# Scores of a cross attention from 32-row products, two row groups at a time

## The chip, the cores and the metric

The kernel runs on one core of a Trainium2 chip. The metric is the device time of one execution in microseconds, as the median of several runs.

## The reference

A Perceiver-like block works on 128 query rows (4 batches of 32 tokens, width 128) and a context of 4 x 512 rows: cross attention, self attention, a mixture of 8 experts, a second cross attention, a causal self attention, a second mixture. The change is in the second cross attention, with 16 heads of width 8:

```python
def _L1_xattn_ref(q, k, v, Wq, bq, Wk, bk, Wv, bv, Wo, bo):
    qh, kh, vh = proj(q, Wq, bq), proj(k, Wk, bk), proj(v, Wv, bv)   # (b, 16, s, 8)
    scores = jnp.einsum('bhqd,bhkd->bhqk', qh, kh) / np.sqrt(D_K).astype(np.float32)
    attn = jax.nn.softmax(scores, axis=-1)
    out = jnp.einsum('bhqk,bhkd->bhqd', attn, vh)
    out = out.transpose(0, 2, 1, 3).reshape(B, -1, N_HEAD * D_K)
    return jnp.einsum('bsi,oi->bso', out, Wo) + bo
...
x = x + _L1_xattn_ref(_layernorm(x, axis=-1), ctx_1024, ctx_1024, ...)
```

## The kernel before

All data stays in SBUF, all arithmetic is fp32, and each engine runs its own program with semaphores between them. The second cross attention is cut into 16 tiles: batch b of 4, head group j of 4; a tile is 128 rows (4 heads x 32 queries) by 512 keys and fills one PSUM bank. The queries are spread into `qbx`, where each head has its own 32 columns and zeros in the rows of all other heads, so that one product over all 128 rows gives a tile of scores. VectorE takes the negated row maximum of a tile, ScalarE the exponential with its row sum, TensorE transposes it in four blocks, VectorE (odd tiles) and ScalarE (even tiles) copy the transposed tile to SBUF, and `values` multiplies it with `vx` on four column groups. TensorE issues the scores two tiles ahead of the transposes; the scores of a tile wait for the exponential of the tile four before it, which held the same bank. VectorE also forms the normalisers (`norm`) and gathers the heads (`own_a`, `own_b`), once a batch. GpSimd spreads the queries of batches 1 to 3.

Of the kernel before, what the change touches and what calls it, by code (L numbers as in the profile page):

```python
# [20 lines left out]
ALU = mybir.AluOpType  # L21
ACT = mybir.ActivationFunctionType
AX = mybir.AxisListType.X

P = 128
B, L, D = 4, 32, 128
NCTX = 512
KC = NCTX // P
H, DH = 16, 8
NJ, HL = 4, 4  # L30
QW = D // NJ
# [9 lines left out]
SCH = float(DH) ** -0.5  # L41
# [11 lines left out]
K_MF = K_ID + P  # L53
# [2 lines left out]
K_IOTA = K_SEL + L  # L56
K_ALIBI = K_IOTA + E0N
K_MH = K_ALIBI + NJ * L
N_CONST = K_MH + H
MASKED = -1e30  # L60

# [4 lines left out]
def shape_constants():  # L67
    k = np.zeros((P, N_CONST), np.float32)
    p = np.arange(P)
    k[:, K_ID:K_ID + P] = np.eye(P)  # L70
    k[:, K_MF:K_MF + HL] = (p[:, None] // DH) % HL == np.arange(HL)
    k[:, K_MQ:K_MQ + NJ] = p[:, None] // QW == np.arange(NJ)
    k[:, K_SEL:K_SEL + L] = p[:, None] % L == np.arange(L)
    k[:, K_IOTA:K_IOTA + E0N] = np.arange(E0N)
    k[:, K_MH:K_MH + H] = (p[:, None] // DH == np.arange(H)) * np.float32(SCH)
    slopes = np.float32(2.0) ** (np.float32(-8.0) * np.arange(1, H + 1, dtype=np.float32) / np.float32(H))
    for j in range(NJ):
        for hl in range(HL):
            t = np.arange(L, dtype=np.float32)
            bias = slopes[j * HL + hl] * (t[None, :] - t[:, None])  # L80
            bias[t[None, :] > t[:, None]] = MASKED
            k[hl * L:(hl + 1) * L, K_ALIBI + j * L:K_ALIBI + (j + 1) * L] = bias
    return k

def build(nc, A, out):
    with ExitStack() as ctx:  # L87
# [8 lines left out]
        s = Sems()  # L96
# [3 lines left out]
        con = sb("con", [P, N_CONST])  # L100
# [9 lines left out]
        wab = sb("wab", [P, E0N, 2, F0])  # L110
# [6 lines left out]
        mask_q = con[:, K_MQ:K_MQ + NJ]  # L117
        sel = con[:, K_SEL:K_SEL + L]
        iota = con[:, K_IOTA:K_IOTA + E0N]
        alibi = con[:, K_ALIBI:K_ALIBI + NJ * L]  # L120
        mask_h = con[:, K_MH:K_MH + H]

        def cv(i):
            return col[:, i:i + 1]
# [4 lines left out]

        qbx = [wab[:, b // 2, b % 2].rearrange("p (h t) -> p h t", t=L) for b in range(B)]

        half = sb("half", [P, 1])
# [58 lines left out]
        kx = sb("kx", [P, B, NCTX])  # L194
# [59 lines left out]
        def bg_bank(u):  # L254

            return 2 + u % 2 if u < B else u - B

        block = ctx.enter_context(nc.Block())

# [24 lines left out]
        @block.gpsimd  # L285
        def _(g):
            g.memset(blank[:], 0.0).then_inc(s["blank"], 1)  # L287
            g.memset(half[:], -0.5).then_inc(s["half"], 1)
            g.memset(euler[:], float(np.e))
            for tile in (kb, vb):  # L290
                last = g.memset(tile[:], 0.0)
            last.then_inc(s["zeros"], 1)
            g.wait_ge(s["half"], 1)

            def rsqrt(k):
                g.wait_ge(s["var"], k + 1)
                g.tensor_tensor(rs[:, k:k + 1], ve[:, k:k + 1], half[:], ALU.pow).then_inc(s["rstd"], 1)  # L297

            rsqrt(0)
            rsqrt(1)  # L300
            rsqrt(2)
            rsqrt(3)
            g.wait_ge(s["tw_d"], 1)
            g.tensor_tensor(tw[:, 1:2], euler[:], tw[:, 0:1], ALU.pow).then_inc(s["tw_e"], 1)
            rsqrt(4)
            g.wait_ge(s["qxT"], 1)
            for b in range(1, B):
                g.tensor_tensor(qbx[b], qxT[:, b * L:(b + 1) * L].unsqueeze(1).broadcast_to([P, H, L]),
                                mask_h.unsqueeze(2).broadcast_to([P, H, L]), ALU.mult).then_inc(s["qbx"], 1)
            rsqrt(5)  # L310
            rsqrt(6)

# [2 lines left out]
        def _(v):  # L315
            steps = [0]

            def step():

                steps[0] += 1  # L320
                return steps[0]
# [250 lines left out]
            v.wait_ge(s["yN_turned"], 4)  # L572
            v.tensor_copy(yT[:], PS[:, 7, 0:P]).then_inc(s["yT"], 1)
            v.wait_ge(s["qx_mm"], 1)
            for h in (slice(0, HL), slice(HL, H)):
                n_heads = h.stop - h.start
                v.scalar_tensor_tensor(qbx[0][:, h], PS[:, 7, 0:L].unsqueeze(1).broadcast_to([P, n_heads, L]), cv(C_BQ1),
                                       mask_h[:, h].unsqueeze(2).broadcast_to([P, n_heads, L]),
                                       ALU.add, ALU.mult).then_inc(s["qbx0"], 1)
            v.tensor_scalar(qxT[:], PS[:, 7, 0:P], cv(C_BQ1), None, ALU.add).then_inc(s["qxT"], 1)  # L580

            def peak(n):
                v.wait_ge(s["sx_mm"], n + 1)
                v.tensor_reduce(nmx[:, n:n + 1], PS[:, n % NJ, :], AX, ALU.max, negate=True).then_inc(s["nmx"], 1)  # L584

            def turned(n):
                v.wait_ge(s["xe_turned"], n + 1)
                if n >= 2 * NJ:
                    v.wait_ge(s["ux_mm"], n // NJ - 1)
                w = slice(0, NCTX if n < B * NJ - 1 else NCTX // 2)  # L590
                v.tensor_copy(xeT[n % (2 * NJ)][:, w], PS[:, 5 if n < B * NJ - 1 else 0, w]).then_inc(s["xeT_odd"], 1)  # L591

            def norm(b):

                v.wait_ge(s["xe"], NJ * (b + 1))
                v.reciprocal(rx[:, b], smx[:, b * NJ:(b + 1) * NJ]).then_inc(s["v_step"], 1)
                v.wait_ge(s["v_step"], step())
                over_heads(rmx[:, b % 2], rx[:, b]).then_inc(s["rmx"], 1)

            def over_heads(dst, inv):  # L600

                return v.tensor_tensor(dst.rearrange("p (j h d) -> p j h d", j=NJ, h=HL),
                                       inv.unsqueeze(2).unsqueeze(3).broadcast_to([P, NJ, HL, DH]),
                                       mask_q.unsqueeze(1).unsqueeze(3).broadcast_to([P, NJ, HL, DH]), ALU.mult)

            def own_a(b):

# [13 lines left out]
                                ALU.add).then_inc(s["aTx"], 1)  # L621

            v.tensor_tensor(tz[:], xs[3][:], row[:, R_BO:R_BO + D], ALU.add).then_inc(s["x3b"], 1)
            for n in range(B * NJ):
                peak(n)
                if 3 <= n and n % 2:
                    turned(n - 2)
                for part, k in ((norm, 4), (own_a, 8), (own_b, 9)):
                    b = (n - k) // NJ
                    if (n - k) % NJ == 0 and 0 <= b < B - 1:  # L630
                        part(b)
            norm(B - 1)
            turned(B * NJ - 1)
            own_a(B - 2)
# [78 lines left out]
        def _(a):  # L713
# [74 lines left out]

            def ex_tile(n):  # L790
                a.wait_ge(s["nmx"], n + 1)
                if n >= 3:
                    a.wait_ge(s["xe_turned"], n - 2)
                a.activation(xe[:, n % 3], PS[:, n % NJ, :], ACT.Exp, bias=nmx[:, n:n + 1],  # L794
                             accum_out=smx[:, n:n + 1]).then_inc(s["xe"], 1)
# [41 lines left out]
        def _(t):  # L837
            def mm(o, lhsT, rhs, start=True, stop=True):
                return t.matmul(o, lhsT, rhs, start=start, stop=stop, skip_group_check=True)  # L839
# [221 lines left out]
            bg(2 * B * KC - piece[0])  # L1061
            t.wait_ge(s["acc"], E0N + 1)

            def score(n):
                b, j = divmod(n, NJ)
                if n < 2:
                    t.wait_ge(s["qbx0"], n + 1)
                if b and j == 0:
                    t.wait_ge(s["qbx"], b)
                if n < NJ:  # L1070
                    t.wait_ge(s["bg_out"], B + n + 1)
                else:
                    t.wait_ge(s["xe"], n - NJ + 1)
                mm(PS[:, j, :], qbx[b][:, j * HL:(j + 1) * HL].rearrange("p h t -> p (h t)"), kx[:, b]).then_inc(s["sx_mm"], 1)

            def copied(n):

# [14 lines left out]
            def values(b):  # L1092

                if b >= 2:
                    t.wait_ge(s["umx"], b - 1)
                t.wait_ge(s["rmx"], b + 1)
                last = t.transpose(PS[:, RX_BANK[b], P:2 * P], rmx[:, b % 2], ident)  # L1097
                if b == B - 1:
                    last.then_inc(s["rmx_turned"], 1)
                for n in range(NJ * b, NJ * (b + 1)):  # L1100
                    copied(n)
                for c in range(KC):
                    for j in range(NJ):
                        q = slice(j * QW, (j + 1) * QW)
                        last = mm(PS[q, 6 + b % 2, 0:P], vx[:, b, c, q], xeT[(NJ * b + j) % (2 * NJ)][:, c * P:(c + 1) * P],
                                  start=(c == 0), stop=(c == KC - 1))
                last.then_inc(s["ux_mm"], 1)

            score(0)
            score(1)  # L1110
            for n in range(B * NJ):
                if n + 2 < B * NJ:
                    score(n + 2)
                if n:
                    turn(n - 1)
                if (n - 5) % NJ == 0 and n >= 5:
                    values((n - 5) // NJ)
            turn(B * NJ - 1)
            values(B - 1)

            mm(PS[:, 5, 0:P], cv(C_BV1).broadcast_to([P, P]), w2[:, 3], stop=False)
# [129 lines left out]
```

## Time and profile before

| What | Value |
|---|---|
| median of 3 runs | 124.06 us (122.04 to 126.41) |
| the profiled execution: its time / its span | 122.61 us / 120.5 us |
| TensorE matmul busy | 110.3 us (92%) |
| VectorE busy | 70.6 us (59%) |
| ScalarE busy | 52.1 us (43%) |
| GpSimd busy | 9.3 us (8%) |
| stretch 64 to 91 us, matmul / VectorE / ScalarE busy | 26.60 / 19.72 / 17.34 us of 27.00 |
| granted TensorE clock in that stretch | 1.00 |

```text
span 120.5 us, 2600 instructions
## 1 busy us (share of the span) xinstructions
PE 110.3 (92%) x983; PEld 92.4 (77%) x983; DVE 70.6 (59%) x232; ACT 52.1 (43%) x136; POOL 9.3 (8%) x20
## 2 busy tenths in 40 slices
PE   6969978789879999999999999999989879899992
PEld 6948778679568999999994566575768758699991
DVE  0323665587841966645748583959785385554552
ACT  4005216677511533335259766574930564023220
POOL 6100001000020100000018200000001000100000
PEclk9999999999999999999999999999999999999999
DMA  2899999999995000000000000000000000000000
GB/s 86 259 397 412 290 415 415 434 416 443 434 395 217 5 0 3 0 0 5 0 3 0 0 0 0 0 5 0 0 5 0 0 0 5 0 0 0 0 8 22
DMA packets 3196, 14.08 MB, mean 117 GB/s; under 512 B 616, under 2 KB 1136, under 8 KB 2160
## 3 DMA queue, kind: packets, MB, share of 16 engines
q1 hardware_dynamic: 3184, 13.92, 29.6%
q8 instruction: 8, 0.13, 0.4%
q14 instruction: 4, 0.03, 0.1%
HBM read 13.85 MB, written 0.07 MB: 115 GB/s over the span
## 4 chain that ended last, share of the span: by engine, by line
PE 67%; issue 11%; DVE 9%; DMA 5%; ACT 2%; POOL 2%; SPq 1%; POOLq 0%; DVEq 0%; ACTq 0%
PE PS L839 59%; PE PS L1089 5%; DMA ctxT<-in_ctxT 5%; POOL rs L297 2%; PE PS L844 1%; ACT kb L729 1%; ACT vb L729 1%; PE PS L976 1%; ACT ex L763 1%; DVE um L439 1%; DVE yN L334 1%; DVE ctxT L591 1%; PE PS L1097 1%; DVE st L326 1%; POOLq L87 0%
## 5 line engine op out<-in xcount | busy, mean ns | idle before, releaser
L839 PE MATMUL PS<-blank 128*128 128x128 f32 x122 | 19.7, 303 | 1.0 <-POOL blank L287 1.0
L839 PEld LDWEIGHTS PS<-blank 128*128 128x128 f32 x122 | 17.7, 216 | 1.3 <-POOL blank L287 1.0
L839 PE MATMUL PS<-kx,wab 128*128 128x512 f32 x32 | 16.1, 602 | 0.0
L839 PE MATMUL PS<-yT,wab 128*128 128x128 f32 x128 | 15.8, 276 | 0.2 <-DVE yT L502 0.2
L787 ACT ACTIVATE sa<-PS,col 128x128 f32<-128x128 f32 x32 | 9.3, 368 | 15.3 <-PE PS L839 15.3
L839 PEld LDWEIGHTS PS<-yT,wab 128*128 128x128 f32 x128 | 14.9, 192 | 0.4 <-DVE yT L502 0.4
L1089 PEld LDWEIGHTS PS<-con,xe 128*128 128x128 f32 x64 | 7.8, 141 | 7.2 <-issue 5.4
L525 DVE SCALAR_TENSOR_TENSOR hT<-PS,col,sa 128x128 f32<-128x128 f32 x32 | 9.1, 344 | 6.7 <-ACT sa L787 3.7
L584 DVE TENSOR_REDUCE nmx<-PS 128x1 f32<-128x512 f32 x16 | 10.7, 683 | 0.8 <-PE PS L839 0.8
L794 ACT ACTIVATE xe<-PS,nmx 128x512 f32<-128x512 f32 x16 | 10.9, 685 | 0.6 <-DVE nmx L584 0.6
L297 POOL TENSOR_TENSOR rs<-ve,half 128x1 f32<-128x1 f32 x7 | 3.9, 551 | 85.6 <-DVE ve L330 71.8
L839 PE MATMUL PS<-yT,wgu 128*128 128x128 f32 x72 | 9.5, 278 | 0.2 <-DVE yT L676 0.2
L1089 PE MATMUL PS<-con,xe 128*128 128x128 f32 x64 | 9.4, 274 | 0.0
L839 PEld LDWEIGHTS PS<-yT,wgu 128*128 128x128 f32 x72 | 8.7, 192 | 0.4 <-DVE yT L676 0.4
L833 ACT ACTIVATE sa<-PS 128x256 f32<-128x256 f32 x9 | 3.5, 384 | 12.6 <-PE PS L839 12.6
L839 PE MATMUL PS<-wdn,hT 128*128 128x128 f32 x64 | 8.4, 277 | 0.0
L839 PEld LDWEIGHTS PS<-wdn,hT 128*128 128x128 f32 x64 | 7.7, 192 | 0.1
L839 PEld LDWEIGHTS PS<-kx,wab 128*128 128x128 f32 x32 | 5.1, 190 | 1.8 <-issue 1.6
L729 ACT ACTIVATE kb<-PS 32x128 f32<-32x128 f32 x12 | 3.2, 268 | 7.1 <-PE PS L839 7.0
L839 PE MATMUL PS<-wdo,hT 128*128 128x128 f32 x36 | 5.4, 278 | 0.0
L839 PE MATMUL PS<-ctxT,w 128*128 128x128 f32 x36 | 5.4, 291 | 0.0
L839 PEld LDWEIGHTS PS<-wdo,hT 128*128 128x128 f32 x36 | 4.7, 192 | 0.2 <-DVE hT L685 0.2
(195 smaller groups left out, 161.3 us busy)
## 6 DMA issues: line engine op xcount, KB each, us to landing
wab<-in_wab SPq DMA_DIRECT2D x4, 1024.0 KB, 16.0
wgu<-in_wgu SPq DMA_DIRECT2D x1, 2304.0 KB, 25.0
wdn<-in_wdn SPq DMA_DIRECT2D x4, 512.0 KB, 16.8
wdo<-in_wdo SPq DMA_DIRECT2D x1, 1152.0 KB, 26.7
ctxT<-in_ctxT SPq DMA_DIRECT2D x1, 1024.0 KB, 6.0
ctxN<-in_ctxN SPq DMA_DIRECT2D x1, 1024.0 KB, 8.4
w<-in_w SPq DMA_DIRECT2D x1, 512.0 KB, 9.3
w<-in_w SPq DMA_DIRECT2D x1, 384.0 KB, 6.4
```

Source lines behind the costliest of these rows:

```text
L297: g.tensor_tensor(rs[:, k:k + 1], ve[:, k:k + 1], half[:], ALU.pow).then_inc(s["rstd"], 1)
L326: v.bn_stats(st6[:, n, :], src[:]).then_inc(s["v_step"], 1)
L334: v.tensor_scalar(yN[:], src[:], mv[:, n, 0:1], rs[:, k:k + 1], ALU.subtract, ALU.mult).then_inc(s["yN"], 1)
L439: return v.tensor_tensor(dst.rearrange("p b (g d) -> p b g d", d=DH), u[:, :, 0:D].rearrange("p b (g d) -> p b g d", d=DH), norm.rearrange ...
L525: v.scalar_tensor_tensor(hT[:, e % 2, f], PS[:, ab_banks(e, f)[1], f * P:(f + 1) * P], cv(C_B1B + n), sa[:, n % 4], ALU.add, ALU.mult).the ...
L584: v.tensor_reduce(nmx[:, n:n + 1], PS[:, n % NJ, :], AX, ALU.max, negate=True).then_inc(s["nmx"], 1)
L729: last = a.activation(dst[r, :, q], src[r], ACT.Copy)
L787: a.activation(sa[:, n % 4], PS[:, ab_banks(e, f)[0], f * P:(f + 1) * P], ACT.Silu, bias=cv(C_B1A + n)).then_inc(s["sa"], 1)
L794: a.activation(xe[:, n % 3], PS[:, n % NJ, :], ACT.Exp, bias=nmx[:, n:n + 1], accum_out=smx[:, n:n + 1]).then_inc(s["xe"], 1)
L833: a.activation(sa1[:, n % 3], PS[:, n % 4, 0:256].rearrange("p (f t) -> p f t", f=FC1), ACT.Silu).then_inc(s["sa1"], 1)
L839: return t.matmul(o, lhsT, rhs, start=start, stop=stop, skip_group_check=True)
L1089: last = t.transpose(PS[:, bank, c * P:(c + 1) * P], xe[:, n % 3, c * P:(c + 1) * P], ident)
```

## The change

Queries are spread per head group only: `qbx` has for each batch 4 heads x 32 columns instead of 16 x 32, each row holding its value in the column block of its head within the group. A score tile is the product of the 32 rows of its head group alone. Tiles go in pairs: two products on two row groups, one maximum over the two banks, and a wait for the pair. The order of TensorE's work and of VectorE's work is given by pairs. The first three normalisers are multiplied out on GpSimd instead of VectorE.

```diff
-        qbx = [wab[:, b // 2, b % 2].rearrange("p (h t) -> p h t", t=L) for b in range(B)]
+        qbx = wab[:, 0, 0].rearrange("p (b h t) -> p b h t", b=B, h=HL)
+        NP = B * NJ // 2
...
             for b in range(1, B):
-                g.tensor_tensor(qbx[b], qxT[:, b * L:(b + 1) * L].unsqueeze(1).broadcast_to([P, H, L]),
-                                mask_h.unsqueeze(2).broadcast_to([P, H, L]), ALU.mult).then_inc(s["qbx"], 1)
+                g.tensor_tensor(qbx[:, b], qxT[:, b * L:(b + 1) * L].unsqueeze(1).broadcast_to([P, HL, L]),
+                                mask_h.unsqueeze(2).broadcast_to([P, HL, L]), ALU.mult).then_inc(s["qbx"], 1)
+            for b in range(B - 1):
+                g.wait_ge(s["rx"], b + 1)
+                if b >= 2:
+                    g.wait_ge(s["ux_mm"], b - 1)
+                over_heads(g, rmx[:, b % 2], rx[:, b]).then_inc(s["rmx"], 1)
...
-            for h in (slice(0, HL), slice(HL, H)):
-                n_heads = h.stop - h.start
-                v.scalar_tensor_tensor(qbx[0][:, h], PS[:, 7, 0:L].unsqueeze(1).broadcast_to([P, n_heads, L]), cv(C_BQ1),
-                                       mask_h[:, h].unsqueeze(2).broadcast_to([P, n_heads, L]),
-                                       ALU.add, ALU.mult).then_inc(s["qbx0"], 1)
+            v.scalar_tensor_tensor(qbx[:, 0], PS[:, 7, 0:L].unsqueeze(1).broadcast_to([P, HL, L]), cv(C_BQ1),
+                                   mask_h.unsqueeze(2).broadcast_to([P, HL, L]), ALU.add, ALU.mult).then_inc(s["qbx0"], 1)
...
-            def peak(n):
-                v.wait_ge(s["sx_mm"], n + 1)
-                v.tensor_reduce(nmx[:, n:n + 1], PS[:, n % NJ, :], AX, ALU.max, negate=True).then_inc(s["nmx"], 1)
+            def peak(p):
+                v.wait_ge(s["sx_mm"], 2 * p + 2)
+                v.tensor_reduce(nmx[:, 2 * p:2 * p + 2], PS[:, 2 * (p % 2):2 * (p % 2) + 2, :], AX, ALU.max,
+                                negate=True).then_inc(s["nmx"], 1)
...
-                v.reciprocal(rx[:, b], smx[:, b * NJ:(b + 1) * NJ]).then_inc(s["v_step"], 1)
-                v.wait_ge(s["v_step"], step())
-                over_heads(rmx[:, b % 2], rx[:, b]).then_inc(s["rmx"], 1)
+                v.reciprocal(rx[:, b], smx[:, b * NJ:(b + 1) * NJ]).then_inc(s["rx"], 1)
+                if b == B - 1:
+                    v.wait_ge(s["rx"], B)
+                    over_heads(v, rmx[:, b % 2], rx[:, b]).then_inc(s["rmx_last"], 1)
...
-            for n in range(B * NJ):
-                peak(n)
-                if 3 <= n and n % 2:
-                    turned(n - 2)
-                for part, k in ((norm, 4), (own_a, 8), (own_b, 9)):
-                    b = (n - k) // NJ
-                    if (n - k) % NJ == 0 and 0 <= b < B - 1:
-                        part(b)
+            for p in range(NP):
+                peak(p)
+                if p % 2 == 0 and p >= 2:
+                    norm(p // 2 - 1)
+                if p >= 1:
+                    turned(2 * p - 1)
+                if p % 2 == 0 and p >= 4:
+                    own_a(p // 2 - 2)
+                    own_b(p // 2 - 2)
...
-                a.wait_ge(s["nmx"], n + 1)
+                a.wait_ge(s["nmx"], n // 2 + 1)
...
-            def score(n):
-                b, j = divmod(n, NJ)
-                if n < 2:
-                    t.wait_ge(s["qbx0"], n + 1)
-                if b and j == 0:
+            def score(p):
+                b = p // 2
+                if p == 0:
+                    t.wait_ge(s["qbx0"], 1)
+                if b and p % 2 == 0:
                     t.wait_ge(s["qbx"], b)
-                if n < NJ:
-                    t.wait_ge(s["bg_out"], B + n + 1)
+                if p < 2:
+                    t.wait_ge(s["bg_out"], B + 2 * p + 2)
                 else:
-                    t.wait_ge(s["xe"], n - NJ + 1)
-                mm(PS[:, j, :], qbx[b][:, j * HL:(j + 1) * HL].rearrange("p h t -> p (h t)"), kx[:, b]).then_inc(s["sx_mm"], 1)
+                    t.wait_ge(s["xe"], 2 * p - 2)
+                for i in range(2):
+                    j = p % 2 * 2 + i
+                    q = slice(j * QW, (j + 1) * QW)
+                    mm(PS[:, j, :], qbx[q, b].rearrange("p h t -> p (h t)"), kx[q, b]).then_inc(s["sx_mm"], 1)
...
             score(0)
             score(1)
-            for n in range(B * NJ):
-                if n + 2 < B * NJ:
-                    score(n + 2)
-                if n:
-                    turn(n - 1)
-                if (n - 5) % NJ == 0 and n >= 5:
-                    values((n - 5) // NJ)
-            turn(B * NJ - 1)
+            for p in range(NP):
+                turn(2 * p)
+                if p + 2 < NP:
+                    score(p + 2)
+                turn(2 * p + 1)
+                if p % 2 == 0 and p >= 2:
+                    values(p // 2 - 1)
             values(B - 1)
```

## Rows read from the trace of the kernel before

**Rows 1.** Chain of waits, 61 to 91 us: start us, us, what, and how many.
```profile
71.08 0.86 PE PS L839 x2
71.94 0.44 PE PS L1089 x4
...
72.48 2.07 PE PS L839 x34
...
78.99 2.07 PE PS L839 x34
```

**Rows 2.** Timeline, two maxima back to back: start us, us, then the instruction.
```profile
85.16 1.27 DVE L584 TENSOR_REDUCE nmx<-PS 128x1 f32<-128x512 f32 x2
```

**Rows 3.** Groups by shape, 65 to 91 us: busy us, mean ns, idle before.
```profile
L591 DVE COPY ctxN<-PS 128x512 f32<-128x512 f32 x4 | 2.8, 689 | 2.9 <-PE PS L1089 2.9
...
L620 DVE TENSOR_REDUCE aTx<-umx 128x32 f32<-128x128 f32 x4 | 1.5, 377 | 0.1
L615 DVE TENSOR_TENSOR umx<-PS,rmT 128x128 f32<-128x128 f32 x4 | 1.2, 292 | 0.4 <-PE PS L839 0.2
```

More of the change, by code:

```diff
@@ L58 @@
 K_MH = K_ALIBI + NJ * L
-N_CONST = K_MH + H
+N_CONST = K_MH + HL
 MASKED = -1e30
@@ L74, in shape_constants @@
     k[:, K_IOTA:K_IOTA + E0N] = np.arange(E0N)
-    k[:, K_MH:K_MH + H] = (p[:, None] // DH == np.arange(H)) * np.float32(SCH)
+    k[:, K_MH:K_MH + HL] = k[:, K_MF:K_MF + HL] * np.float32(SCH)
     slopes = np.float32(2.0) ** (np.float32(-8.0) * np.arange(1, H + 1, dtype=np.float32) / np.float32(H))
@@ L120, in build @@
         alibi = con[:, K_ALIBI:K_ALIBI + NJ * L]
-        mask_h = con[:, K_MH:K_MH + H]
+        mask_h = con[:, K_MH:K_MH + HL]
         def cv(i):
@@ L256, in bg_bank, with over_heads @@
             return 2 + u % 2 if u < B else u - B
+        def over_heads(engine, dst, inv):
+            return engine.tensor_tensor(dst.rearrange("p (j h d) -> p j h d", j=NJ, h=HL),
+                                        inv.unsqueeze(2).unsqueeze(3).broadcast_to([P, NJ, HL, DH]),
+                                        mask_q.unsqueeze(1).unsqueeze(3).broadcast_to([P, NJ, HL, DH]), ALU.mult)
         block = ctx.enter_context(nc.Block())
@@ L595, in norm @@
                 v.wait_ge(s["xe"], NJ * (b + 1))
-                v.reciprocal(rx[:, b], smx[:, b * NJ:(b + 1) * NJ]).then_inc(s["v_step"], 1)
-                v.wait_ge(s["v_step"], step())
-                over_heads(rmx[:, b % 2], rx[:, b]).then_inc(s["rmx"], 1)
[L600 to L604, printed above, removed]
+                v.reciprocal(rx[:, b], smx[:, b * NJ:(b + 1) * NJ]).then_inc(s["rx"], 1)
+                if b == B - 1:
+                    v.wait_ge(s["rx"], B)
+                    over_heads(v, rmx[:, b % 2], rx[:, b]).then_inc(s["rmx_last"], 1)
             def own_a(b):
@@ L1095, in values @@
                     t.wait_ge(s["umx"], b - 1)
-                t.wait_ge(s["rmx"], b + 1)
+                t.wait_ge(s["rmx"] if b < B - 1 else s["rmx_last"], b + 1 if b < B - 1 else 1)
                 last = t.transpose(PS[:, RX_BANK[b], P:2 * P], rmx[:, b % 2], ident)
```

## The prediction

> Where the change acts, TensorE bounds the kernel: the chain of waits runs through it almost alone, four transposes in 0.44 us and then one score tile in 0.86 us, in strict turn, and one batch takes 78.99 - 72.48 = 6.51 us [rows 1].
>
> What is removed is TensorE time. A score tile becomes two passes over 32 rows instead of 128, with the same 512 columns, so alone it should last as long; the gain needs the two tiles of a pair to run side by side. That side-by-side work happens is seen in the value products: 32 passes of 128 columns on four column groups take 2.07 - 0.86 = 1.21 us, while four transposes of 128 columns take 0.44 us, so 32 in line would take 3.5 us [rows 1]. If pairs overlap fully, a batch costs TensorE 2 x 0.86 + 4 x 0.44 + 1.21 = 4.7 us; if only the second pass of one with the first of the other, 5.5 us.
>
> VectorE then becomes the equal limit. Two maxima back to back take 1.27 us now [rows 2] and the merged one should take much the same. A batch needs 2 x 1.27, two copies of 0.69, and small operations of about 1.2 us by estimate, the two of 0.29 and 0.38 among them [rows 3]: 5.1 us. The move of the normaliser to GpSimd takes 0.3 us out of that. Both engines run in order and wait for each other through four banks, so I take 5.6 us a batch, 0.9 us less than before, over four batches 3.6 us. The first exponential starts some 0.3 us later, behind a maximum over two banks, but the first transposes no longer stand behind four scores; I call that even.
>
> The strongest way to the other side: the two row groups do not overlap in fp32 and the merged steps only lengthen the loop from score to exponential, so a batch costs 7 us and the kernel takes 126 us.
>
> I predict 120.6 us, range 118.2 to 123.2; chances 0.68 faster by over 2%, 0.27 within 2%, 0.05 slower by over 2%.

## The result and the profile after

| | before | changed |
|---|---|---|
| median of 10 runs | 123.30 us (122.04 to 126.41) | 127.46 us (126.71 to 129.59) |
| ratio, 95% interval | | 1.038 (1.032 to 1.044) |
| profiled execution: time / span | 122.61 / 120.5 us | 126.43 / 124.6 us |
| mean granted TensorE clock | 1.00 | 0.959 |
| first score to the start of the last value products | 63.09 to 88.74: 25.65 us | 63.21 to 92.91: 29.70 us |

The kernel became slower by 3.8%. The medians are over all timed executions, while each ratio leaves out those over 1.5% above the fastest of the same kernel, so that it is not exactly the quotient of the medians. In the two profiled executions the stretch of the change grew by 4.05 us, the span by 4.1 us: all of that loss lies there.

The page of the changed kernel: busy times, then the rows of TensorE and of its clock in 40 slices of the span:
```profile
PE 110.6 (89%) x983; PEld 91.0 (73%) x983; DVE 68.8 (55%) x220; ACT 52.3 (42%) x136; POOL 8.6 (7%) x23
...
PE   6969888789969999999986999998769979899992
...
PEclk9999999999999999999999555899999999999999
```
The totals tell nothing: TensorE's busy time is the same as before (110.3 us). The row PEclk does: three slices at 5, which before was 9 throughout. Less work in the scores and a halved clock about cancel in the busy time.

Busy time by stretch, changed kernel (columns: stretch, its length, busy us of TensorE, of its weight loads, VectorE, ScalarE, GpSimd, each with its instructions; then the granted clock, the DMA share and GB/s):
```profile
64.00:68.00 4.00, 2.49 (x14) 1.01 (x12) 2.36 (x2) 3.47 (x7) 0.46 (x2) 1.00 0.00 0
68.00:72.00 4.00, 4.00 (x15) 1.85 (x14) 1.91 (x3) 2.77 (x8) 0.40 (x1) 0.59 0.00 0
...
68.75:78.95 10.20, 10.20 (x61) 5.72 (x59) 5.63 (x8) 4.47 (x12) 0.45 (x2) 0.50 0.01 2
78.95:89.00 10.05, 9.22 (x87) 5.52 (x90) 6.13 (x13) 6.52 (x16) 0.75 (x2) 1.00 0.00 0
```
TensorE is busy in 2.49 of the 4 us from 64 (before: 4.00). From 68.75 to 78.95 us the granted clock is 0.50 and TensorE is busy without a gap; then it is 1.00 again.

Timeline where the idle time lies (start, us, instruction, idle before it and what ended it), first the four scores of the kernel before, then the changed kernel:
```profile
63.09 3.65 PE L839 MATMUL PS<-kx,wab 128*128 128x512 f32 x8
```
```profile
63.21 1.88 PE L845 MATMUL PS<-kx,wab 32*128 32x512 f32 x8
...
64.41 2.36 DVE L593 TENSOR_REDUCE nmx<-PS 128x2 f32<-128x1024 f32 x2 [0.95 <-PE PS L845]
65.67 0.69 ACT L800 ACTIVATE xe<-PS,nmx 128x512 f32<-128x512 f32 x1 [0.45 <-DVE nmx L593]
...
66.50 0.66 PE L1098 MATMUL PS<-con,xe 128*128 128x128 f32 x4 [1.41 <-ACT xe L800]
```
The four first scores are done after 1.88 us; then TensorE has nothing until the first exponential, which stands behind a maximum over two banks. This pause of 1.41 us did not exist before, where the four 128-row scores took 3.65 us and the next work followed without a gap.

The chain of waits of the changed kernel (start, us, what):
```profile
69.92 2.00 PE PS L845 x4
71.92 1.90 PE PS L1098 x8
73.82 2.01 PE PS L845 x4
...
77.09 1.87 PE PS L845 x32
...
80.63 1.02 PE PS L1098 x8
...
81.69 1.13 PE PS L845 x4
82.82 0.59 PE PS L1098 x4
...
83.52 1.05 PE PS L845 x32
```
In answer to [rows 1]: at half clock a pair of scores takes 2.00 us, eight transposes 1.90 and the value products of a batch 1.87; at full clock a pair 1.13, eight transposes 1.02, the value products 1.05.

VectorE's groups by shape, 65 to 95 us of the changed kernel:
```profile
L593 DVE TENSOR_REDUCE nmx<-PS 128x2 f32<-128x1024 f32 x8 | 9.6, 1214 | 1.0 <-PE PS L845 1.0
...
L601 DVE COPY ctxN<-PS 128x512 f32<-128x512 f32 x4 | 2.8, 688 | 5.8 <-PE PS L1098 5.8
...
L625 DVE TENSOR_REDUCE aTx<-umx 128x32 f32<-128x128 f32 x4 | 1.5, 375 | 0.1
...
L620 DVE TENSOR_TENSOR umx<-PS,rmT 128x128 f32<-128x128 f32 x4 | 1.2, 291 | 0.4 <-PE PS L845 0.3
```
The merged maximum takes 1.21 us, little under the 1.27 us of two single ones [rows 2]; the copies and gathers are unchanged [rows 3], only the wait of these copies for the transposes grew, 2.9 to 5.8 us.

### The profile page after: what moved, and what is told of

It is laid out like the page before. It is cut to its first block, busy times and chain, and to the rows that moved or that the text cites. A ratio compares the mean times of both kernels' runs of the same rounds, so it can differ in the third digit from the quotient of the medians.

```text
span 124.6 us, 2591 instructions
## 1 busy us (share of the span) xinstructions
PE 110.6 (89%) x983; PEld 91.0 (73%) x983; DVE 68.8 (55%) x220; ACT 52.3 (42%) x136; POOL 8.6 (7%) x23
## 4 chain that ended last, share of the span: by engine, by line
PE 63%; issue 12%; DVE 10%; DMA 5%; ACT 3%; POOL 2%; SPq 1%; POOLq 0%; DVEq 0%; ACTq 0%
PE PS L845 53%; PE PS L1098 8%; DMA ctxT<-in_ctxT 5%; DVE nmx L593 2%; POOL rs L304 2%; PE PS L850 1%; ACT xe L800 1%; ACT kb L735 1%; ACT vb L735 1%; PE PS L982 1%; ACT ex L769 1%; DVE um L451 1%; DVE yN L346 1%; DVE st L338 0%; POOLq L87 0%
## 5 line engine op out<-in xcount | busy, mean ns | idle before, releaser
L845 PE MATMUL PS<-blank 128*128 128x128 f32 x122 | 19.0, 295 | 1.0 <-POOL blank L294 1.0
L845 PEld LDWEIGHTS PS<-blank 128*128 128x128 f32 x122 | 17.0, 209 | 1.3 <-POOL blank L294 1.0
L1098 PE MATMUL PS<-con,xe 128*128 128x128 f32 x64 | 11.5, 321 | 3.2 <-ACT xe L800 2.8
L845 PE MATMUL PS<-kx,wab 32*128 32x512 f32 x32 | 10.5, 762 | 0.2
L593 DVE TENSOR_REDUCE nmx<-PS 128x2 f32<-128x1024 f32 x8 | 9.6, 1214 | 1.0 <-PE PS L845 1.0
L601 DVE COPY ctxN<-PS 128x512 f32<-128x512 f32 x4 | 2.8, 688 | 5.8 <-PE PS L1098 5.8
L601 DVE COPY ctxT<-PS 128x512 f32<-128x512 f32 (+1 forms) x4 | 2.5, 622 | 4.7 <-PE PS L1098 4.7
```

Source lines behind the costliest of these rows:

```text
L593: v.tensor_reduce(nmx[:, 2 * p:2 * p + 2], PS[:, 2 * (p % 2):2 * (p % 2) + 2, :], AX, ALU.max, negate=True).then_inc(s["nmx"], 1)
L1098: last = t.transpose(PS[:, bank, c * P:(c + 1) * P], xe[:, n % 3, c * P:(c + 1) * P], ident)
```

## The experiments

Each was timed in interleaved rounds with the kernel before, whose median was 123.30 us beside the changed kernel, 122.66 us beside the next three of the table and 123.06 us beside the last three.

| what ran | median | ratio | granted clock in its executions |
|---|---|---|---|
| changed kernel | 127.46 | 1.038 | 0.933 to 0.959 in 12 |
| pause filled, 128-row work | 122.88 | 1.001 | 0.986 to 1.00 in 10 |
| kernel before with a pause | 124.70 | 1.014 | 1.00 in 3, 0.986 in 1 |
| changed, but 128-row scores | 126.28 | 1.034 | 1.00 in 4 |
| pause filled, 32-row work | 123.37 | 1.001 | 0.999 to 1.00 in 3, 0.946 in 1 |
| 32-row scores in the old order | 131.47 | none | 0.947 to 0.948 in 3, 1.00 in 1 |
| pause filled, single maxima | 121.34 | 0.986 | 0.998 to 1.00 in 4 |

### The pause filled

```diff
             score(0)
             score(1)
+            fill(5, 6)
             for p in range(NP):
```

> Six products of the blank tile (12 passes, about 1.3 us at 0.107 us each) go in between the second pair of scores and the first transposes, where TensorE has nothing for 1.40 us. They compute nothing that is used. Theory A, the pause: it is this idle stretch that takes the clock down to half 2.2 us after its end; then the granted clock stays at 1.00, the 10.2 us between 68.75 and 79 us shrink to 5 to 6 us, the span falls from 124.6 to about 119.5 to 120.5 us and the time to 121 to 122.5 us. Theory B, the 32-row products: the clock falls since a product over 32 rows counts for less work than one over 128; then it falls here too, at about the same place, and the time stays within 1 us of 127. Theory C, the clock is a bystander and the coarser pair order costs the time: the clock may stay at 1.00, but the time stays above 125 us.

Measured: 122.88 us, ratio 1.0014 (0.9975 to 1.0052); the clock was 1.00 in the profiled execution (span 121.6 us) and 0.986 or more in all ten. The same kernel with TensorE kept at work in the pause is 4.6 us faster than the changed one. Theory A holds, B falls in this form, and C falls as the explanation of the loss. But the time is at the upper edge of what A said: at full clock nothing is gained over the kernel before. From the first score to the start of the last value products it took 63.80 to 89.81, 26.01 us, against 25.65 before. Busy time in that stretch, the kernel before and then this one (columns as above):
```profile
63.09:88.74 25.65, 25.27 (x198) 15.40 (x197) 19.03 (x42) 18.03 (x43) 3.06 (x3) 1.00 0.00 1
```
```profile
63.80:89.81 26.01, 22.88 (x209) 13.59 (x209) 17.11 (x30) 18.26 (x43) 2.31 (x6) 1.00 0.00 1
```
TensorE idles 3.1 us of it instead of 0.4, though the first pause is filled. The filler and the transposes behind it, in the timeline:
```profile
65.62 1.60 PE L845 MATMUL PS<-blank 128*128 128x128 f32 x12
67.10 0.66 PE L1098 MATMUL PS<-con,xe 128*128 128x128 f32 x4
```
The transposes start 1.48 us after the filler; expected were about 1.3 us for its twelve passes, at 0.107 us each. A score tile of two passes of 512 columns takes 0.86 us [rows 1], by estimate 0.86 / 8, about 0.107 us, for 128 columns. Blank passes in a row came a little slower, as two stretches of them in the changed kernel show:
```profile
4.60 0.61 PE L845 MATMUL PS<-blank 128*128 128x128 f32 x4
...
32.60 2.40 PE L845 MATMUL PS<-blank 128*128 128x128 f32 x20
```
Sixteen more of them take 1.79 us, 0.112 us each.

Its chain of waits shows why; first around the first batch, then a whole batch in the middle:
```profile
67.86 1.13 PE PS L845 x4
68.98 0.60 PE PS L1098 x4
...
69.61 0.69 DVE ctxN L601
70.30 1.14 DVE nmx L593
...
72.30 0.66 PE PS L1098 x4
...
74.88 1.01 PE PS L845 x32
75.89 0.59 PE PS L1098 x4
76.48 1.06 PE PS L845 x4
77.53 1.02 PE PS L1098 x8
...
78.59 1.13 PE PS L845 x4
79.72 0.59 PE PS L1098 x4
80.31 0.11 PE PS L1106
80.42 1.05 PE PS L845 x32
```
Between 69.6 and 72.3 us the chain leaves TensorE: VectorE holds the next maximum back behind the copy of an earlier tile, whose transposes stand behind a pair of scores. The batch in the middle, from one group of value products to the next, takes 80.42 - 74.88 = 5.54 us and is all TensorE. The windows show the same; VectorE is busy in 4.03 us of it:
```profile
74.88:80.42 5.54, 5.50 (x61) 3.25 (x65) 4.03 (x8) 2.65 (x8) 0.40 (x1) 1.00 0.00 0
```
Nearer the end TensorE waits again, as no further scores are left to fill its time:
```profile
87.81 1.32 PE L1098 MATMUL PS<-con,xe 128*128 128x128 f32 x8 [1.03 <-ACT xe L800]
```
The clock stayed at 1.00 behind this pause of 1.03 us.

### A pause in the kernel before

```diff
             for n in range(B * NJ):
+                if n == 0:
+                    t.wait_ge(s["xe"], 2)
                 if n + 2 < B * NJ:
                     score(n + 2)
```

> The kernel before, with 128-row products and its own order, but TensorE waits for the second exponential before it issues the third score tile: it has then worked about 1.7 us on two tiles (the changed kernel: 1.9 us on four) and idles some 1.7 us. Theory A, the pause: the clock falls to half some 2 us after TensorE resumes and stays there for about 10 us; since this stretch is bound by TensorE throughout, the time rises by 1.7 us for the pause and 4 to 5 us for the clock, to about 129 us. Theory B, the 32-row products: no such product here in this stretch, the clock stays at 1.00 and only the pause is lost, 1 to 1.7 us, about 124.5 to 125 us.

Measured: 124.70 us, ratio 1.014 (1.004 to 1.023). Timeline, where TensorE takes up work again:
```profile
66.94 1.55 PE L839 MATMUL PS<-kx,wab 128*128 128x512 f32 x3 [1.67 <-ACT xe L794]
```
The pause is 1.67 us, longer than the 1.41 us of the changed kernel, and the clock stayed at 1.00 in the profiled execution and in two others; 2.0 us were lost, little more than the pause. That is what B said. One of the four executions had a mean clock of 0.986, as one of the kernel before also had; none came down to the 0.933 to 0.959 of the changed kernel. So in these four executions a pause of this length alone did not bring that fall. What follows the pause differs too: here 128-row scores, in the changed kernel transposes; the two differences were not separated.

### The changed kernel with 128-row scores

```diff
-                    q = slice(j * QW, (j + 1) * QW)
-                    mm(PS[:, j, :], qbx[q, b].rearrange("p h t -> p (h t)"), kx[q, b]).then_inc(s["sx_mm"], 1)
+                    mm(PS[:, j, :], qbx[b][:, j * HL:(j + 1) * HL].rearrange("p h t -> p (h t)"), kx[:, b]).then_inc(s["sx_mm"], 1)
```
(and the full spread of the queries, with its mask, as before)

> The changed kernel with its pairs, its merged maximum and its order, but the full spread of the queries and products over all 128 rows: one pair takes TensorE 1.72 us instead of about 1.1 and leaves no pause at the start. Theories A and B both say that the clock stays at 1.00; the time is then that of the pair order with the old products, some 0.5 to 1.5 us over the kernel before (a pair costs 1.72 + 0.88 us of TensorE, as before, and now waits for a maximum over two banks): 123.5 to 125 us, so faster than the changed kernel. Theory C, the pair order costs the time whatever the clock: 127 us or more.

Measured: 126.28 us, ratio 1.034 (1.025 to 1.042), clock 1.00; first score to the start of the last value products 29.37 us. The clock did as A and B said, the time did not: the order by pairs costs 3.6 us with the old products, over twice the upper bound given. Its chain of waits, around the first batch and then at two groups of value products:
```profile
70.25 0.69 DVE ctxN L604
70.94 1.14 DVE nmx L596
...
76.20 1.01 PE PS L848 x32
...
82.66 1.01 PE PS L848 x32
```
A batch in the middle takes 82.66 - 76.20 = 6.46 us, as before [rows 1]; the loss lies at the start and at the end of the attention, where the chain leaves TensorE as with the pause filled. The pause ahead of the first transposes was only 0.41 us here, so this run does not tell what 128-row scores with a pause of 1.4 us would do in this order. Against the run with the pause filled, the 32-row products give back 3.4 us.

### The pause filled with work on 32 rows

```diff
             score(0)
             score(1)
+            for _ in range(6):
+                mm(PS[:, 5, 0:P], blank[0:QW], blank[0:QW])
```

> The same as the run with the pause filled, but the six products of the blank tile (12 passes of 128 columns, about 1.3 us) use only 32 of its rows, so TensorE is as long at work and on a quarter of the rows. They compute nothing that is used. Theory A, being idle in the pause is what matters: the clock stays at 1.00, the time is that of the run with the full fill, 122.9 us within 0.7. Theory B, work over 32 rows counts for little: the clock falls to half near 68.7 us as in the changed kernel, and the time is 126.5 to 128 us.

Measured: 123.37 us, ratio 1.001 (0.996 to 1.007), clock 0.999 to 1.00 in three executions; the fourth had 0.946 and 128.15 us. The fill did not do what it was built for. On row group 0 it slid under the scores of row groups 2 and 3, as the timeline shows, and left the end of the pause open:
```profile
64.39 0.59 PE L845 MATMUL PS<-kx,wab 32*128 32x512 f32 x1
64.50 1.05 PE L845 MATMUL PS<-blank 32*128 32x128 f32 x8
...
66.39 0.66 PE L1098 MATMUL PS<-con,xe 128*128 128x128 f32 x4 [0.83 <-ACT xe L800]
```
A single pass over 32 rows is recorded with 0.59 us, as long as one over 128 rows (0.593 us). In the profiled execution the pause was still 0.83 us; the clock stayed up in three executions of four. The run speaks for A, without settling it.

### 32-row scores alone, in the old order

```diff
-                mm(PS[:, j, :], qbx[b][:, j * HL:(j + 1) * HL].rearrange("p h t -> p (h t)"), kx[:, b]).then_inc(s["sx_mm"], 1)
+                q = slice(j * QW, (j + 1) * QW)
+                mm(PS[:, j, :], qbx[q, b].rearrange("p h t -> p (h t)"), kx[q, b]).then_inc(s["sx_mm"], 1)
```
(the kernel before, with this and the smaller spread of the queries)

> One part of the change alone: 32-row products and the small query spread, in the order, with the waits and the single maxima of the kernel before. The first four scores then overlap and end some 1.3 us earlier, about 0.9 us ahead of the first transposes; after that a score stands alone between two groups of transposes and takes 0.86 us as before. Theory A (idleness of TensorE alone): the pause is shorter than the 1.4 us that brought the fall and than the 1.7 us that did not, the clock stays at 1.00 and the time is that of the kernel before, 122 to 123.5 us. Theory B (32-row work counts for little): all scores of the stretch are now such work, the clock falls to half for about 10 us of a stretch bound by TensorE, and the time is 126 to 129 us.

Measured: 131.2 to 132.2 us in three executions at a clock of 0.947 to 0.948, and 126.28 us in one at 1.00. The level of the clock parts them, so one ratio over all four would mean little. Of one at 0.948, the pause, and the chain of waits first at half clock, then at full clock:
```profile
66.19 0.65 PE L1087 MATMUL PS<-con,xe 128*128 128x128 f32 x4 [0.97 <-ACT xe L791]
```
```profile
69.75 2.00 PE PS L836 x2
71.75 1.05 PE PS L1087 x4
...
82.50 1.05 PE PS L836 x2
83.55 0.59 PE PS L1087 x4
```
Here a pause of 0.97 us was followed by the fall, shorter than the 1.67 us that was not. Theory A, which said that the clock would stay up, missed. With 32-row scores in the old order the clock was thus lost in three executions of four, as B said, and kept in one. The time is above B's 126 to 129 us, since a second cost appears, at full clock: a score and its transposes take 1.05 + 0.59 us instead of 0.86 + 0.44 us [rows 1], though they have the same columns. There are two switches a tile between 32-row and 128-row work; put down to them, the difference is about 0.17 us each (0.34 us a tile), an estimate of 16 x 0.34 = 5.4 us for the attention if all of it stood on the path; the one execution at full clock was 3.2 us slower than the kernel before.

### Pause filled, single maxima

```diff
+            fill(5, 4)
...
-                v.wait_ge(s["sx_mm"], 2 * p + 2)
-                v.tensor_reduce(nmx[:, 2 * p:2 * p + 2], PS[:, 2 * (p % 2):2 * (p % 2) + 2, :], AX, ALU.max,
-                                negate=True).then_inc(s["nmx"], 1)
+                for n in (2 * p, 2 * p + 1):
+                    v.wait_ge(s["sx_mm"], n + 1)
+                    v.tensor_reduce(nmx[:, n:n + 1], PS[:, n % NJ, :], AX, ALU.max, negate=True).then_inc(s["nmx"], 1)
...
-                a.wait_ge(s["nmx"], n // 2 + 1)
+                a.wait_ge(s["nmx"], n + 1)
```

> The changed kernel with the pause filled (four products of the blank tile, 8 passes, since the first exponential comes earlier) and with one maximum for each tile again, so that the first exponential of a pair waits for one bank and not for two. Clock at 1.00. Theory P, the merged maximum is what makes the pair loop long: the first exponential of each pair comes about 0.55 us earlier, in 8 pairs 2 to 4 us, and the time falls from 122.9 to 119.5 to 121 us. Theory Q, the loop is long since VectorE takes its copies and gathers in a fixed order between two maxima and they wait for transposes: the time stays at 122.3 to 123.3 us, and the wait of the maxima for TensorE stays small.

Measured: 121.34 us, ratio 0.986 (0.982 to 0.990), from 1.001 with the merged maximum, so 1.9 us by the ratios; first score to the start of the last value products 24.00 us instead of 26.01. P holds in kind; the gain is just under its 2 to 4 us and the time just above its range. The filler is four products here and six there, and what that adds was not measured alone; but 1.0 us of the 2.0 us lies behind the second group of value products (from there to the last ones 80.35 to 89.81 us with the merged maximum, 78.96 to 87.39 us with single ones), far from the filler. The last pair in the two timelines, first with the merged maximum, then with single ones:
```profile
85.73 1.22 DVE L593 TENSOR_REDUCE nmx<-PS 128x2 f32<-128x1024 f32 x1
86.98 0.69 ACT L800 ACTIVATE xe<-PS,nmx 128x512 f32<-128x512 f32 x1 [1.75 <-DVE nmx L593]
```
```profile
83.84 1.28 DVE L594 TENSOR_REDUCE nmx<-PS 128x1 f32<-128x512 f32 x2
84.56 0.69 ACT L800 ACTIVATE xe<-PS,nmx 128x512 f32<-128x512 f32 x1 [1.22 <-DVE nmx L594]
```
The exponential starts 1.25 us after its maximum began in one, 0.72 us in the other.

## Why the prediction was wrong

**The main cause.** TensorE lost its clock. In the changed kernel the granted clock is 0.50 for 10.2 us in which TensorE works without a gap, and returns to 1.00 afterwards. With six products of a blank tile put into the pause of 1.4 us ahead of the fall, and nothing else changed, the clock stayed between 0.986 and 1.00 in ten executions and the kernel took 122.88 us instead of 127.46 us: 4.6 us less, while the kernel before took 122.66 to 123.3 us. The whole measured loss is this term, and the prediction had none for it.

**The step that failed: 5.6 us a batch, added up from durations at full clock, with the start of the attention called even.** The clock was taken as given, though the change makes TensorE's work there smaller and opens an idle time of 1.41 us that the old scores had filled. The prediction had the first exponential come some 0.3 us later, which held (2.46 us after the first score instead of 2.11 us), and the first transposes no longer behind four long scores. It did not see that TensorE then has nothing to do between the end of the scores and that exponential. The kernel before has products of a blank tile at many waits; where it takes work away, the change puts none. The rival named as the strongest, row groups that do not overlap, did not occur: eight passes of 512 columns took 1.88 us, where four tiles had taken 3.65 us.

**What brings the fall is shown only in part.** It came with the pause: filled with 128-row products, the clock stayed at 0.986 or more in ten executions. It came with the 32-row work as well, as far as the runs reach: the kernel before with a pause of 1.67 us kept its clock (1.00 in three executions, 0.986 in one), while 32-row scores in the old order lost it in three executions of four after a pause of 0.97 us. A pause of 1.03 us at the end of the attention, with no scores behind it, did not bring a fall either. Which property of that work counts (rows in use, less time at work, the gaps of each switch, the larger share of transposes) was not separated, nor was what follows the pause: transposes in the kernels that lost the clock, 128-row scores in the one that kept it after the longest pause. 128-row scores in the order by pairs with a pause of 1.4 us were not run. The trace shows two levels of the clock, 1.00 and 0.50, and the fall 2.2 us after the pause of 1.41 us had ended; why it comes then, no run shows.

**The second step that failed: 0.9 us gained in each of four batches.** Even with the clock held nothing was left of the 3.6 us: with the pause filled, the first score to the start of the last value products took 26.0 us against 25.7 us before. TensorE's own work in this stretch did fall by about what was forecast, from 25.3 us to 22.9 us less 1.4 us of blank products, 21.5 us. But the time in which it had no such work grew from 0.4 to about 4.5 us: the filled pause of 1.4 us and 3.1 us of idle time, 2.2 us of it in the last 8.8 us. (The ends of products are modelled in the trace, so these sums are good to some tenths.) The one batch that holds the same work in both orders, between the first and the second group of value products, took 5.5 us instead of 6.5 us: the forecast holds there, and it was carried over to the start and the end, where it does not. Two causes, the second by estimate:
- The order by pairs makes the way from score to exponential longer. With the pairs and 128-row scores the kernel took 126.28 us, 3.6 us more than before, though its middle batch took 6.5 us as before; the 32-row products only pay that back (122.88 us). Part of it is the merged maximum, which saves VectorE 0.06 us of work and in the last pair let the first exponential start 1.25 us after the maximum began instead of 0.72 us. With single maxima again and a shorter filler the kernel took 121.34 us, 1.7 us less than the kernel before beside it (123.06 us) and by the ratios 1.9 us less than with the merged one (1.0 us of it in the last two batches, where the filler does not reach); the middle batch stayed at 5.5 us.
- Changes between 32-row and 128-row products went with lost time. At full clock a lone 32-row score took 1.05 us and the transposes behind it 0.59 us, where 128-row ones took 0.86 and 0.44 us. So a batch cost TensorE 5.5 us, and not the 4.7 us that the prediction gave for full overlap: its two pairs took 1.06 and 1.13 us instead of 0.86, its transposes 2.20 us instead of 1.76. Put down to the changes, that is about 0.17 us each, an estimate from the four times of the lone score and its transposes; no run parted the changes from the rest of the order.

**What was right, and what was luck:** row groups overlap (a pair of scores took 1.06 to 1.13 us, a lone one 1.05 us); the merged maximum takes as long as two (1.21 against 1.27 us); and a batch in the middle gains 1 us once the clock is held. That its 5.5 us are so near the 5.6 us forecast is in part luck: these were meant as TensorE and VectorE at equal limits with waits between them, and in the trace TensorE is busy in all but 0.04 us of that batch, VectorE in only 4.0 us.

## What to carry to other kernels

Where a change takes work from TensorE, look for the idle time that it opens, and keep the clock in the sum as a term: here one pause of 1.4 us among 32-row products cost 4.6 us. In the profile the row of the granted clock is read before the busy times, since less work at a lower clock can leave the busy time as it was (110.6 us against 110.3 us here, with 10.2 us at a clock of 0.50). A lone 32-row product between transposes of another shape lost time here (1.64 us a tile instead of 1.30), while a pair on two row groups gained (1.13 + 0.59 us, where two 128-row scores and four transposes take 2 x 0.86 + 0.44). A gain found in a middle batch is not carried over to the first and the last, where an engine can run out of work. And an operation merged over two tiles on the path from one engine to the next delayed the first of them for almost no work saved (the first exponential of the last pair 1.25 us after the maximum began instead of 0.72 us, for 0.06 us of work).

## What was not expected of the hardware

- A switch between 32-row and 128-row work went with about 0.17 us of TensorE, an estimate: 1.05 + 0.59 us a tile instead of 0.86 + 0.44 us, over two switches. The kernel before shows the like: four transposes right behind its value products, which use 32 columns, take 0.60 us (at 86.50 us of its span), and 0.44 us elsewhere.
- Products on a free row group ran beside those in flight: blank 32-row products issued behind the last scores did so, starting at 64.50 us with a score of 0.59 us begun at 64.39 us.
- The time at half clock is not the same in each execution: mean clocks of 0.933 to 0.959 in the changed kernel; by estimate the time at half clock is (1 - 0.959) x 2 x 124.6 = 10.2 us at 0.959, as the profiled execution shows it, and about 13.6 us at 0.946 (span 126.3 us).
